# Slot blocks of 492 columns, a gate stage with four row buffers and earlier routing, and twin expert weights

## The diff under test

A block of slots has 4 x 123 = 492 columns in place of 4 x 128 = 512, so tiles of slots have 123 partitions and an expert has 1968 slots. In the gate stage there are four row buffers; the first x block, the gate's weights and its bias are loaded at the end of `edges`; choosing, counting and slot giving for a block are placed earlier in the next block. In `experts`, w1 and w2 have raw buffers of their own and two sets of split buffers each; the next expert's w1 is split in block 2 and its w2 in block 3 of the expert before.

```diff
-        self.block = 512
-        self.blocks = ceil_div(self.capacity, self.block)
+        self.blocks = ceil_div(self.capacity, 4 * P)
+        self.slot_tile = ceil_div(self.capacity, 4 * self.blocks)
+        self.block = 4 * self.slot_tile
...
 def edges(...):            # the end of SP's program
             in_threes(sp, DC, C, without_edges)
+            first = z.turn * P
+            sp.dma_start(T["gate_x_first"][:], x[0:first, :].rearrange("(t p) n -> p t n", p=P)).then_inc(gate_loaded, 16)
+            sp.dma_start(T["gate_w"][:], gate_w.rearrange("(k p) e -> p k e", p=P)).then_inc(gate_loaded, 16)
+            sp.dma_start(T["gate_b"][:], ...to_broadcast([P, 2 * z.turn, z.experts])).then_inc(gate_loaded, 16)
             sp.wait_ge(zeroed, 16 * ZC)
+            sp.wait_ge(gate_loaded, 48)
...
 def route(...):
-    TR, XR, RR = 3, 4, 3
+    TR, XR, RR = 3, 4, 4
...
-            load(0)
-            sp.dma_start(gw[:], ...).then_inc(w_loaded, 16)
-            sp.dma_start(gb[:], ...).then_inc(w_loaded, 16)
             load(1)
+            load(2)
             for b in range(NB):
                 store(b)
-                if b + 2 < NB:
+                if 2 < b + 2 < NB:
                     load(b + 2)
...                         # ScalarE
-                for u in range(max(k, more)):
-                    if u < k:
-                        copy(firsts[b] + u)
+                for u in range(k):
                     if u < more:
                         relu(b + 1, u)
-                    if u == k // 2 and b > 0:
+                    copy(firsts[b] + u)
+                    if u == 2 and b > 0:
                         exps(b - 1)
                 deviations(b)
+                for u in range(k, more):
+                    relu(b + 1, u)
...                         # VectorE
-                    if b > 0 and u == k // 3:
+                    if b > 0 and u == 2:
                         choose(b - 1)
-                    if b > 0 and u == k - 2:
+                    if b > 0 and u == 5:
                         give_slots(b - 1)
...                         # TensorE
-                    if b > 0 and u == sizes[b] // 2 + 1:
+                    if b > 0 and u == 3:
                         count(b - 1)
...
 def experts(...):
-        w_raw = sb("w_raw", [P, K1 * z.hidden])
-        w1s, w2s = (w_raw[:].rearrange("p (k n) -> p k n", k=k) for k in (K1, K2))
-        w1_high, w1_low = sb("w1_high", [P, K1, z.hidden]), sb("w1_low", [P, K1, z.hidden])
-        w2_high, w2_low = sb("w2_high", [P, K2, z.dim]), sb("w2_low", [P, K2, z.dim])
+        w1s, w2s = sb("w1_raw", [P, K1, z.hidden]), sb("w2_raw", [P, K2, z.dim])
+        w1_highs, w1_lows = ([sb(f"w1_{n}{i}", [P, K1, z.hidden]) for i in range(2)] for n in ("high", "low"))
+        w2_highs, w2_lows = ([sb(f"w2_{n}{i}", [P, K2, z.dim]) for i in range(2)] for n in ("high", "low"))
...                         # SyncE: behind the loads of the slot rows of a block
-                if b == 1:
-                    load_w2(m, i)
+                if b == 1 and not (last_pair(m) and i == 1):
+                    load_w1(*next_expert(m, i))
+                if b == 2 and not (last_pair(m) and i == 1):
+                    load_w2(*next_expert(m, i))
-            all_blocks(sp, load_x, load_w)
+            load_w1(0, 0, True)
+            load_w2(0, 0, True)
+            all_blocks(sp, load_x)
...                         # TensorE: i is the expert's parity; the second layer likewise
-                            op = nc.tensor.matmul(psH[f % HR][:], w[:, k, f * P:(f + 1) * P].bitcast(F32R),
+                            op = nc.tensor.matmul(psH[f % HR][:, 0:z.block], w[:, k, f * P:(f + 1) * P].bitcast(F32R),
...                         # VectorE
-                v.wait_ge(h_ready, e * NB * K2)          # split_w1
+                v.wait_ge(h_ready, (e - 1) * NB * K2)
-                v.wait_ge(y_ready, e * NB * M)           # split_w2
+                v.wait_ge(y_ready, (e - 1) * NB * M)
...
-                    if b == 0 and f == 1:
-                        split_w2(m, i, first and i == 0)
+                    if b == 0 and f == 1 and first and i == 0:
+                        split_w2(0, 0, True)
+                    if b == 2 and f == 1 and not (last_pair(m) and i == 1):
+                        split_w1(*next_expert(m, i))
+                    if b == 3 and f == 1 and not (last_pair(m) and i == 1):
+                        split_w2(*next_expert(m, i))
...
                 if not last:
                     split_x(*following(m, i, b), False)
-                    if b == NB - 1:
-                        split_w1(*following(m, i, b)[0:2], False)
```

More of the change, by code:

```diff
@@ L536, in in_threes, with edges @@
         group(numbered(max(a, b), end))
-def edges(nc, z, edge_attr, T, D, acc):
+def edges(nc, z, edge_attr, x, gate_w, gate_b, T, D, acc):
     C, G, W, DC = z.chunks, CHUNK_STEPS, z.row, z.dot_chunks
@@ L593, in edges @@
         zeros_set, zeroed, acc_zeroed = sem("zeros_set"), sem("zeroed"), sem("acc_zeroed")
+        gate_loaded = sem("gate_loaded")
         zeros = sb("zeros", [P, 2, z.slot_row])
-        ZC = z.experts * z.slots // (2 * P)
-        assert z.experts * z.slots == ZC * 2 * P and 3 + ZC < DC - 1
+        ZP = z.slot_tile
+        ZC = z.experts * z.slots // (2 * ZP)
+        assert z.experts * z.slots == ZC * 2 * ZP and 3 + ZC < DC - 1
         ZW = z.dim
@@ L671, in with_zeros @@
                     chunk_masks(i, n, c)
-                    sp.dma_start(D["buf"][ds(c * 2 * P - 6 * P, 2 * P), :].rearrange("(p k) n -> p k n", k=2), zeros[:])\
+                    sp.dma_start(D["buf"][ds(c * 2 * ZP - 6 * ZP, 2 * ZP), :].rearrange("(p k) n -> p k n", k=2), zeros[0:ZP])\
                       .then_inc(zeroed, 16)
@@ L686, in _ @@
             in_threes(sp, DC, C, without_edges)
+            first = z.turn * P
+            sp.dma_start(T["gate_x_first"][:], x[0:first, :].rearrange("(t p) n -> p t n", p=P)).then_inc(gate_loaded, 16)
+            sp.dma_start(T["gate_w"][:], gate_w.rearrange("(k p) e -> p k e", p=P)).then_inc(gate_loaded, 16)
+            sp.dma_start(T["gate_b"][:], gate_b.rearrange("(a b e) -> a b e", a=1, b=1).to_broadcast([P, 2 * z.turn, z.experts]))\
+              .then_inc(gate_loaded, 16)
             sp.wait_ge(zeroed, 16 * ZC)
+            sp.wait_ge(gate_loaded, 48)
         @block.vector
@@ L1047, in route @@
         xb = [sb(f"gate_x{i}", [P, 2 * U, z.dim]) for i in range(2)]
+        x_of = lambda b: T["gate_x_first"] if b == 0 else xb[b % 2]
         rows = [sb(f"slot_row{i}", [P, 2 * U, R]) for i in range(RR)]
@@ L1052, in route @@
         std = sb("gate_std", [P, 2 * U])
-        gw, gb = sb("gate_weights", [P, K, E]), sb("gate_bias", [P, 2 * U, E])
+        gw, gb = T["gate_w"], T["gate_b"]
         gwc = sb("gate_centred", [P, K, E])
@@ L1067, in route @@
         psC, psG = ps("route_ps"), ps("gate_mean_ps")
-        w_loaded, w_summed, w_centred, inv_ready = map(sem, ("gate_w_loaded", "gate_w_summed", "gate_w_centred", "inv_ready"))
+        w_summed, w_centred, inv_ready = map(sem, ("gate_w_summed", "gate_w_centred", "inv_ready"))
         x_loaded = [sem(f"gate_x_loaded{i}") for i in range(2)]
+        x_loads = lambda b: 16 * (len(range(2 - b % 2, b + 1, 2)) + (b == last))
         sent = [sem(f"rows_sent{i}") for i in range(RR)]
@@ L1087, in load @@
                 full = sizes[b] - (b == last)
-                if b >= 2:
+                if b >= 3:
                     sp.wait_ge(x1_ready, end(b - 2))
@@ L1173, in add @@
             def add(b, u):
-                if u == 0:
-                    v.wait_ge(x_loaded[b % 2], 16 * uses(b, 2) + 16 * (b == last))
+                if u == 0 and b > 0:
+                    v.wait_ge(x_loaded[b % 2], x_loads(b))
                 v.wait_ge(relu_ready, firsts[b] + u + 1)
                 row = rows[b % RR][:, u, 0:z.dim]
-                nc.vector.tensor_tensor(row, row, xb[b % 2][:, u, :], ALU.add).then_inc(x1_ready, 1)
+                nc.vector.tensor_tensor(row, row, x_of(b)[:, u, :], ALU.add).then_inc(x1_ready, 1)
             def statistics(b, u):
@@ L1334, in experts @@
 def experts(nc, z, w1, b1, w2, b2, T, D, out):
-    E, NB, K1, K2, TB = z.experts, z.blocks, z.k1, z.k2, z.block // P
+    E, NB, K1, K2, TB, PR = z.experts, z.blocks, z.k1, z.k2, 4, z.slot_tile
     HR, RAW, M, R = 4, 3, 2, z.slot_row
@@ L1349, in experts @@
         assert K1 * z.hidden == K2 * z.dim and NB == 4 and z.dim == M * P
-        w_raw = sb("w_raw", [P, K1 * z.hidden])
-        w1s, w2s = (w_raw[:].rearrange("p (k n) -> p k n", k=k) for k in (K1, K2))
-        w1_high, w1_low = sb("w1_high", [P, K1, z.hidden]), sb("w1_low", [P, K1, z.hidden])
-        w2_high, w2_low = sb("w2_high", [P, K2, z.dim]), sb("w2_low", [P, K2, z.dim])
+        w1s, w2s = sb("w1_raw", [P, K1, z.hidden]), sb("w2_raw", [P, K2, z.dim])
```

(95 more changed lines are left out.)

5 lines of the change are left out of this document (1 added, 4 removed).

## What the kernel has to compute

```python
x = x + gnn(layernorm(x), edge_index, edge_attr, Wn, bn, We, be, attn)   # relu of softmax-weighted sums per node
h = layernorm(x)
C = ceil(1.25 * T / E)                        # T = 12500 tokens, E = 8 experts: 1954
probs = softmax(h @ gate_w + gate_b); idx = argmax(probs); prb = probs[idx]
pos = rank of the token among those of its expert, in order   # cumsum of one-hot rows
kept = pos < C
buf[idx, pos] = h                             # [E, C, 256]
ybuf = relu(buf @ w1 + b1) @ w2 + b2          # 256 -> 1024 -> 256, float32
x = x + nan_to_num(ybuf[idx, min(pos, C - 1)] * (prb * kept))
```

## The kernel as it stood

| what | value |
|---|---|
| median of 3 runs | 3395.47 us (3394.56 to 3400.73) |
| profiled execution, its own time | 3392.97 us |
| profiled execution, span of the trace | 3391.2 us |
| busy PE / DVE / ACT / POOL | 2555.5 / 2092.4 / 1904.2 / 1865.6 us |
| gate stage, from its first load to the first load of the experts | 2301.05 to 2560.58 us |
| slot rows loaded per block | 520.0 KB, 3.7 us to landing |
| gate's x loaded per block | 1792.0 KB, 15.4 us to landing |

### One profiled run, no edit

One profiled execution on the slowest core, in us unless ns is written; L12 is line 12 of the kernel. 1 busy time (PEld: TensorE's weight loads), 2 busy tenths in 40 slices (PEclk: granted clock), 3 DMA queues, 4 the chain that ended last, 5 costly groups with the idle time before them and its releaser, 6 DMA issues. The chain is left out here.

```text
span 3391.2 us, 56543 instructions
## 1 busy us (share of the span) xinstructions
PE 2555.5 (75%) x9027; PEld 1715.9 (51%) x9027; DVE 2092.4 (62%) x9574; ACT 1904.2 (56%) x4921; POOL 1865.6 (55%) x1944
## 2 busy tenths in 40 slices
PE   6836777777777777777776777765556999999998
PEld 5723343434434444344433343435555777877776
DVE  6556666666666666666666666654533665666664
ACT  3546565655656656565565656655433555555554
POOL 4067777777777777777777777760551112111121
PEclk9957777676777776776677767875557999999999
DMA  6666666665666666665555655433532212112110
GB/s 189 184 186 170 169 173 172 174 173 169 169 173 180 170 169 171 168 181 157 157 156 160 163 160 156 109 94 121 194 116 74 62 45 63 56 55 70 62 43 14
DMA packets 423706, 460.17 MB, mean 136 GB/s; under 512 B 71719, under 2 KB 353754, under 8 KB 423447
## 3 DMA queue, kind: packets, MB, share of 16 engines
q0 software_dynamic: 91344, 243.87, 26.1%
q1 hardware_dynamic: 305123, 187.58, 18.9%
q10 hardware_dynamic: 26980, 26.23, 2.5%
HBM read 389.00 MB, written 77.70 MB: 138 GB/s over the span
## 5 line engine op out<-in xcount | busy, mean ns | idle before, releaser
L613 POOL DMA_INDIRECT gathered<-node_rows,chunk_src x1664 | 1590.4, 956 | 607.2 <-issue 462.7
L1004 PE MATMUL sums<-gathered,onehot 128*128 128x257 f32 x3328 | 1422.8, 555 | 470.5 <-DVE node_sums L855 202.1
L1004 PEld LDWEIGHTS sums<-gathered,onehot 128*128 128x128 f32 x3328 | 762.6, 263 | 947.0 <-issue 401.6
L934 ACT ACTIVATE onehot<-dist,prob,neg_prob 128x128 f32<-128x128 f32 x1664 | 806.0, 484 | 505.8 <-PE sums L1004 499.1
L855 DVE TENSOR_TENSOR node_sums<-sums,node_sums 128x257 f32 x1560 | 648.5, 416 | 67.8 <-DVE node_sums L855 35.8
L923 ACT ACTIVATE dist<-iota,neg_pos 128x128 f32<-128x128 f32 x1664 | 643.6, 387 | 8.2 <-issue 8.1
L1667 POOL DMA_INDIRECT out<-slot_out,slot_rows x128 | 140.6, 1098 | 697.0 <-DVE slot_out L1627 665.3
L703 DVE CUSTOM_DVE_ANT_0 edge_rows<-edge_rows,we_attn 128x128 f32<-128x128 f32 x1568 | 433.3, 282 | 6.2 <-DMA edge_rows<-in_edge_attr 6.1
L1573 DVE TENSOR_TENSOR h_low<-h_raw,h_high 128x512 fp32r<-128x512 f32 x256 | 175.6, 690 | 299.4 <-ACT h_high L1540 299.4
L852 DVE SCALAR_TENSOR_TENSOR node_sums<-node_sums,factor,sums 128x257 f32 x104 | 50.2, 482 | 416.9 <-PE sums L1004 228.1
L1537 ACT ACTIVATE h_raw<-exp_psH,b1s 128x512 f32<-128x512 f32 x256 | 178.5, 697 | 148.0 <-PE exp_psH L1472 135.3
(11 more groups left out here) (218 smaller groups left out, 3054.1 us busy)
## 6 DMA issues: line engine op xcount, KB each, us to landing
edge_rows<-in_edge_attr SPq DMA_DIRECT2D x195, 512.0 KB
gathered<-node_rows,chunk_src POOLq DMA_INDIRECT x1664
expert_rows<-zeros SPq DMA_DIRECT2D x64, 260.0 KB
slot_rows<-expert_rows SPq DMA_DIRECT2D x32, 520.0 KB, 3.7
w_raw<-in_L_ffn_w SPq DMA_DIRECT2D x16, 1024.0 KB, 5.9
node_rows<-node_row ACTq DMA_DIRECT2D x13, 903.0 KB, 7.2
node_x<-in_x ACTq DMA_DIRECT2D x13, 896.0 KB, 6.5
gate_x<-in_x SPq DMA_DIRECT2D x6, 1792.0 KB, 15.4
```

The costliest lines, as they stand in the source:

```text
L613: pool.indirect_dma_start(rows[i][:, g, 0:W], None, D["table"][:, :], bass.IndirectOffsetOnAxis(idx[i][:, g:g + 1], 0)).then_inc(gathered[ ...
L934: nc.scalar.activation(onehot[:, g % RING, :], dist[:, g % RING, :], ACT.Relu, scale=neg_prob[i][:, g:g + 1], bias=prob[i][:, g:g + 1]).th ...
L1004: nc.tensor.matmul(sums[g % RING][:, 0:S], onehot[:, g % RING, :], rows[i][:, g, 0:S], start=True, stop=True).then_inc(step_summed, 1)
```

## Expected

The prediction took POOL's scatters, waiting for slot numbers, to pace the gate stage and PE to bound the experts. It summed 82 + 26 + 19 - 3 = 124 us to 3271 us, range 3245 to 3303.

## Measured

The kernel now needs 3.7% less time.

The changed kernel takes 3271.62 us (median of 4 runs, 3269.04 to 3272.62) against 3396.98 us for the kernel before (3394.56 to 3400.73): ratio 0.9629, 95% interval 0.9612 to 0.9646. The two profiled executions have spans of 3391.2 and 3270.3 us; the table splits their difference at events that both traces have. "First product" is the first matrix product of the experts, "last product" the end of the last one.

A forecast was written before the change was run, and what follows sets the result against it.

The forecast's parts named there:

- The mechanism forecast: Gate stage: with three row buffers a block's ReLU waits for scatters of three blocks earlier; fourth buffer and earlier routing break this.
- The gate stage's sum: Gate stage: about 65 us from block pace plus about 20 us from early loads, counted cautiously as 82 us gained.
- The pace: Gate stage: blocks' scatters, 32.06 us apart, would start 21 to 22 us apart, with DMA engines nearly full.
- seven blocks' worth gain: Gate stage: seven blocks' worth of the faster pace gain about 65 us.
- Loading the first x block, the gate's weights and bias early: Gate stage's first block: loaded behind the edges, most of PE's 24.2 us wait goes, about 20 us gained.
- The columns: Expert stage, bound by PE: 492 of 512 columns save 0.8 us per block, 26 us in 32 blocks.
- The seams between experts: Joints between experts: 3.8 us per seam, 27 us; twin weights move splits under PE's work, counted as 19 us gained.
- The expected price: Expert stage: each split still costs VectorE 3.6 us and may delay a transpose, so seams count only 19 us.
- The experts' start: Start of the expert stage: the first rows queue behind w2, 3 us lost.
- The way to a slower kernel: VectorE's chain holds every expert block 4 us (128 us lost), full DMA takes the gate gain: about 3430 us; chance 0.02.

## Review

### Why the prediction came out, and where its steps failed

The forecast was 3271 us, and 3271.62 us were measured: the sum was met to a microsecond, but several of its terms were not; they cancelled, so that it came so close is luck. By the two traces the gate stage gained 1.8 us more than forecast and the stretch from the experts' first to their last product 56.1 us where 45 were forecast. Against that stand a start of the experts that cost 3.6 us more than forecast, and losses that the forecast did not have: 4.1 us ahead of the gate stage, 2.3 us at the end, and 6.0 us at the beginning that the change does not explain.

**The main cause** is the fourth row buffer in the gate stage. Set alone in the kernel before, it took 57.7 us off the time (3340.75 us against 3398.45 us) and 58.7 us off the gate stage; taken away alone from the changed kernel, it cost 42.3 us (3313.88 us), with ScalarE waiting 49.1 us again for scatters to land. In the kernel before that wait was 65.4 us, and the fourth buffer alone left 3.4 us of it. The mechanism forecast, that with three buffers a block's ReLU waits for the scatters of three blocks earlier, is what these two runs show. The forecast named the buffer and the earlier routing together; the routing at its old places costs only 4.2 us of the gate stage while there are four buffers. The three parts, each measured by itself, nearly add up: 58.7 us for the buffer, 20.4 us for the early loads and 4.2 us for the routing make 83.3 us of the stage's 83.8 us.

**The gate stage's sum** was forecast at 82 us and measured at 83.8 us, by two errors that offset. The pace was put at 21 to 22 us per block, because VectorE and nearly full DMA engines were expected to hold it; it is 19.1 us, set by POOL's 14 scatters. From 2353 to 2468 us VectorE was busy 77.5 of 115 us and the DMA engines 69%. And the step "seven blocks' worth gain" is wrong: in the kernel before only five intervals between blocks were long, while the last two already ran at 18.9 and 18.6 us; the five match the five times that ScalarE waited for landed scatters. Five intervals gave 58.7 us where seven were to give 65 us. The 65 us did not follow from the pace either: seven intervals that fall from 32.06 to 21 or 22 us would give 70 to 77 us.

**Loading the first x block, the gate's weights and bias early** was forecast to gain about 20 us. Inside the gate stage it does: with the loads put back there the stage takes 20.4 us more. What the forecast didn't see is the price where the loads went: they now lie ahead of the last gathers, and VectorE waits 22.15 us for gathers of one chunk. With the bias loaded once per partition in place of 14 times, the time from the last gather to the gate stage falls from 28.9 to 24.3 us. So about 5 us of the gain are given back, and with the loads put back the kernel as a whole is 14 us slower, not 20. The forecast also took the 24.2 us that TensorE waited for the bias as a load that came late; in the kernel before that load itself took 21.3 us to land. Whether loading the bias once per partition, left in the gate stage, would have removed that wait without any move was not tried.

**The columns** were forecast at 26 us by a block of an expert that shrinks by 0.8 us. It shrinks by 1.00 us (24.07 to 23.07 us, at a granted clock of 1.00 in both), 32 us in 32 blocks: the mechanism is right and the term too small. The forecast took 8.4 ns off each product of 232.5 ns; measured are 10.70 us for 48 products, 222.9 ns each, 9.6 ns less, so the whole spacing goes by columns (0.959 against 492/512 = 0.961), not only a part of it. With 512 columns again the span from the first to the last product grows by 32.6 us.

**The seams between experts**, the time by which an expert took longer than four of its blocks (100.15 against 96.3 us), were forecast to give 19 of their 27 us. First to last product fell by 56.1 us, of which 32 are columns; 24 us are left for the seams and the first block. With 512 columns and the twin weights it is measured by itself: 772.5 us where the kernel before took 796.1 us, 23.6 us less. The expected price, 3.6 us of splitting that delays a transpose, is not in the chain: the block that splits takes 23.07 us as the others do. The longest gap in the chain of the changed kernel between those products is 1.74 us, once.

**The experts' start** was forecast to lose 3 us because the first slot rows queue behind w2, the weights of the second layer. The loss is 6.6 us and that step is wrong. With 512 columns the rows queue behind w2 just as much, and the first product comes 16.5 us after the first load, 0.7 us later than before the change. The other 5.9 us come from the height of the tiles: rows of 123 partitions load at about 70 GB/s, where w2 and rows of 128 partitions together move at 276 to 380 GB/s. The Trainium skill says on its page "DMA: Bandwidth & Descriptors", in the section "Why a DMA increments its semaphore by 16 and not by 1", that a DMA is spread over the largest number of engines, up to 16, that divides the sizes of the slowest dimensions of both its sides; for 123 that is 3. The trace agrees: a busy share of about 0.2 during those loads, beside 3/16 = 0.19. The same tiles lengthen the end by 2.3 us, where a scatter by POOL takes 1.40 us in place of 0.97 us; this step was missing. So 492 columns are worth 24 us in the measured times (3295.92 us with 512), not 32.

**Not explained by the change:** the first gather comes at 186.2 us in the changed kernel's trace and at 180.2 us before, in code that the change doesn't touch. Over all eight traces, two of which run the kernel before's own code there, it lies between 180.2 and 186.2 us with no order by what was changed; what sets it in one execution was not followed up. The profiled execution of the kernel before took 3392.97 us, 4 us under its median; so the two spans differ by 120.9 us and the medians by 125.4 us.

The way to a slower kernel, VectorE's splits holding up every block by 4 us and full DMA engines in the gate stage, did not come: blocks are bound by TensorE, at 23.07 us each. Its sum was off too: 128 us lost, nothing gained in the gate stage and the other terms kept lead from 3395 us to about 3481 us, not to 3430 us.

### What to carry to other kernels

When work passes through a ring of buffers whose release is a landed DMA, write down the cycle (fill, route, send, land, refill) in blocks; if it is longer than the ring, one more buffer may be worth more than all reordering, and its gain is the wait times the number of intervals that really show the wait. A tile height that saves columns on TensorE can have a price on the DMA engines, as 123 rows had here: read the GB/s strip at a stage's start, where nothing hides a load. A load that is moved out of a wait lands among other transfers: look at who waits there afterwards.

### What the hardware showed unexpectedly

- A load of 56 KB, 8 numbers repeated 14 times on each of 128 partitions, took 20.8 us to land and held back gathers of another queue, so that a wait of about 4.5 us became 22.15 us; it did so in each of the four traces that have it there (22.09 to 22.22 us). In the gate stage of the kernel before, where no gathers ran, it took 21.3 us as well. Between 2246 and 2250 us the changed kernel's DMA engines moved 9 GB/s at a busy share of 0.06: the engines look idle while the gathers wait. With 4 KB, once per partition, the load took 4.8 us. The Trainium skill's page "DMA: Bandwidth & Descriptors", section "Rules for kernel authors", says that small transfers pay mostly overhead and should be joined into a large one; the trace agrees, as the 8 KB of the gate's weights took 5.6 us and the 896 KB of x beside them 5.4 us. So the size of the load does not explain the 20.8 us. What sets it apart in the program is its 14 runs of 32 bytes per partition: that stretch (2236 to 2268 us) has 2517 packets under 512 B, and with the bias loaded once it has 806 (2234 to 2262 us). What in the chip holds the other queue was not tried.
- With four row buffers in the kernel before, TensorE was busy 95.86 of 100 us (2355 to 2455 us) and its granted clock stayed at 0.50, the level of 1.2 GHz; with three it was busy 72.22 of 127 us (2377 to 2504 us) at the same 0.50. The stage gained its time without any help from the clock.
- Tiles of 123 rows use about 0.2 of the DMA engines on loads (69 to 76 GB/s), and a scatter of them takes 1.40 us of POOL's time in place of 0.97 us.
